# Four chained attention layers: the value bias folded into the values, loads reordered, small-head layers' preparations reordered

## The chip, the cores and the metric

One core of a Trainium2 chip. The metric is device time in microseconds of one launch; lower is better. PE is TensorE (matmul), DVE VectorE, ACT ScalarE, POOL GpSimd, SP SyncE, which here only issues loads.

## The reference, cut to what matters

All in float32, batch 4, width 256. Layer 0 is two cross-attention blocks with 16 heads of 128 and 256 keys plus one learned bias token, and an MLP; layers 1 to 3 have 16, 16 and 32 heads of width 16, 16 and 8. The change's numbers turn on layer 0's block:

```python
kh = (kv_in @ wk + bk).reshape(b, t, H, K)
vh = (kv_in @ wv + bv).reshape(b, t, H, K)
kh = jnp.concatenate([kh, jnp.broadcast_to(bias_k, (b, 1, H, K))], axis=1)
vh = jnp.concatenate([vh, jnp.broadcast_to(bias_v, (b, 1, H, K))], axis=1)
weights = jax.nn.softmax(jnp.einsum('bqhk,bthk->bhqt', qh, kh) / scale, axis=-1)
ctx = jnp.einsum('bhqt,bthk->bqhk', weights, vh).reshape(b, q_len, H * K)
x = res + ctx @ wo + bo
```

## The kernel before

Accuracy of float32 comes from splitting each operand into a high and a low fp32r part: a product is three matmuls (`mm3`, lines 113 to 117). A float32 tile in PSUM or in a staging buffer is therefore always drained twice: ACT writes the rounded high part, DVE subtracts it from the source and writes the low part (names in h and l: QTh, QTl, Vh, Vl, PTh, PTl, OTh, OTl; the key tile KT holds both).

Layer 0's attention is one loop of 128 head steps t (2 blocks x 4 batches x 16 heads) and four more that drain it; each engine has its own function with the same loop (`attn_pe`, `attn_act`, `attn_dve`, `attn_pool`, `attn_sp`), and semaphore counts join them. An engine works strictly in the order that its function writes. In step t TensorE does the scores of t, the queries and keys of t+1, the values of t (two steps fill one PSUM bank, VB, which is drained every odd step), the output product ("project") of t-4, probabilities times values ("attend") of t-3, and the transposes of the probabilities ("turn_p") of t-2. ACT drains queries and keys of t+1 (lines 821, 822), takes the exponentials E of t (831), copies values (838), heads (848) and turned probabilities (843). DVE takes maxima (931), the low parts of queries and keys (938, 940), of values (947), heads (963) and probabilities (958), the reciprocals of the sums (954) and, once per 16 steps, the layer norm of a later batch (154, 917, 924). POOL copies the bias token's key column (1068), scales E by the reciprocals (1078), and once per 16 steps adds the output bias (1061) and takes an rsqrt (142, 144).

Weights and context come as 256 KB pieces that SP loads into four staging slots in one order; each is split into high (ACT, lines 294 and 296) and low (DVE, lines 305 and 308) in fixed steps: two per step at t = 0 to 14, 55 to 70 and 119 to 130 (`pieces_at`). A slot is loaded again when its low part is done.

The value bias: since a head's weights sum to 1 over keys and bias token, bv and bias_v enter the block's output as 17 rows (16 heads and a constant) that depend only on the bias token's weight. POOL gathers these weights in a tile pb (line 1076); TensorE turns pb once per batch (`turn_pb`, line 749), multiplies the 17 bias rows with the output weights once per block (`value_biases`, 48 matmuls, at t = 15 and 79; its operands BVh and BVl are made on DVE at t = 1 and 50; the result is Cst), and adds pb times Cst to the batch's output bank as its last term (`close`, line 757).

Layers 1 to 3 (`heads_pe` and its siblings) run steps of their own. What a step does beside the scores stands in tables: IN_LAYER says in which step of a batch the next batch's turned tokens (t), keys (k), queries (q) and values (v) are prepared, IN_MLP in which step of the MLP ahead of the layer the first batch's are, HELD the order in which they take a shared bank, and NEXT_NORMS the norms for the MLP that follows. Finished queries and keys go through DMAs into the tiles Q and K (line 1898 reads them). POOL turns the score maxima into two parts np (lines 2117 to 2119), which TensorE transposes (line 1966). `keep_busy` puts spare matmuls into the steps' thin places.

Of the kernel before, what the change touches and what calls it, by code (L numbers as in the profile page):

```python
# [89 lines left out]


# [186 lines left out]
def piece_act(c, k):  # L278
# [30 lines left out]


# [101 lines left out]
def mlp_pe(c, s, prev, nxt):  # L412
# [23 lines left out]
    def fc2(i):  # L436
# [3 lines left out]
        w.wait_ge(S["dve_split"], chunk_done(cb, f // 2))  # L440
# [138 lines left out]
def mlp_end(c, w, m):  # L579
# [27 lines left out]
class Attn:  # L607
    def __init__(self, c, sb):
# [14 lines left out]
        self.accB, self.S0, self.S1, self.QKB, self.VB, self.PTB, self.OTB, self.MISC = c.B  # L623


def attn_sp(c, s):
# [5 lines left out]

    load_x(0)
# [7 lines left out]
    for k in range(4, 40):  # L641
        piece_sp(c, k)
    w.wait_ge(S["pool_xb"], 4)
    sp.dma_start(s.bo[:], dram["rows"][ROWS["bo1"]]).then_inc(S["ld_bo"], 16)
    for k in range(40, 92):
        piece_sp(c, k)


def attn_pe(c, s, nxt):
    S, pe, w = c.S, c.pe, c.pe_w  # L650

    def warm(n):
        for _ in range(n):
            pe.matmul(s.QKB[:, 0:256], c.units[:, 0:128], c.units[:], start=True, stop=True)

    def turn_x(n):
# [4 lines left out]
        w.wait_ge(S["act_pbT"], n - 1)  # L661
        w.wait_ge(S["act_cst"], (n + 2) // 4)
        turn4(pe, s.MISC, s.scr["xn"], c.ident).then_inc(S["pe_hT"])

    def queries_keys(i):
# [4 lines left out]
        w.wait_ge(S["dve_split"], chunk_done(ch, 1))  # L670
        w.wait_ge(S["dve_split"], ctx_done(b // 2))
        w.wait_ge(S["dve_hlo"], n + 1)
        w.wait_ge(S["dve_kl"], i)
        for d in range(2):
            at = d * 256 + o
            mm3(pe, s.QKB[:, 0:256], W[:, at:at + 128], W[:, CH + at:CH + at + 128],
                c.hTh[:, d, x], c.hTl[:, d, x], d == 0, d == 1)
        for d in range(2):
# [5 lines left out]
    def values(i):  # L684
# [3 lines left out]
        w.wait_ge(S["dve_split"], chunk_done(8 * a + p, 2))  # L688
# [39 lines left out]
    def project(i):  # L728
# [13 lines left out]
    def turn_pb(n):
        w.wait_ge(S["pool_p"], 16 * n + 16)
        w.wait_ge(S["dve_hf"], min(n + 2, 8))
        w.wait_ge(S["act_cst"], n // 4 + 1)
        if n == 7:
            w.wait_ge(S["m_hf"], 2)
        for t in range(2):
            m = pe.transpose(s.MISC[0:32, t * 128:t * 128 + 128], s.pb[:, n % 2, t, :], c.ident[:])
        m.then_inc(S["pe_pbT"])  # L750

    def close(n):

        w.wait_ge(S["act_pbT"], n + 1)
        w.wait_ge(S["act_cst"], n // 4 + 1)
        for t in range(2):
            m = pe.matmul(s.accB[:, t * 256:t * 256 + 256], s.pbT[:, t * 128:t * 128 + 128], s.Cst[:],
                          start=False, stop=True, skip_group_check=True)
        m.then_inc(S["pe_close"])

    def value_biases(a):
        w.wait_ge(S["dve_bv"], a + 1)
        w.wait_ge(S["dve_split"], chunk_done(8 * a + 7, 3))
        w.wait_ge(S["dve_hf"], 4 * a + 2)
# [1555 lines left out]
```

## Time and profile before

| | us |
|---|---|
| median of 2 runs | 1389.22 |
| their range | 1387.95 to 1390.49 |
| the profiled execution | 1371.31 |
| its span | 1370.0 |
| busy in the span: PE, DVE, ACT, POOL | 1298.7, 908.5, 741.3, 533.7 |

The profiled execution was one of its own and took less than the runs that were timed. Its rows give start and length of each instruction; busy times are summed by engine. Matmuls overlap: each row shows some 0.28 us, while the starts lie closer together, so a TensorE row's price is the distance of starts. "Idle before" is the time that an engine had nothing to do ahead of the row, and behind the arrow stands what released it. PEclk is the clock that TensorE was granted, as a share of 2.4 GHz.

### The profile page before, as it was taken

How to read it: one execution, taken by the hardware profiler on the slowest of the kernel's cores; microseconds unless marked ns; L12 is line 12 of the kernel's file. 1: busy time of each engine (PE TensorE's matmuls, PEld its weight loads, DVE VectorE, ACT ScalarE, POOL GpSimd, SP SyncE). 2: the span in 40 equal slices, each digit the busy share in tenths (PEclk: the TensorE clock that was granted, in tenths of full speed). 3: DMA queues.
4: the chain of work that ended last, by engine and by line, in shares of the span. 5: the costliest groups of instructions: out<-in, count | busy, mean ns of one | idle time of the engine just before them, and what ended most of it. 6: DMA issues, size and time to landing. Idle time of an engine off the chain costs nothing. (4 is left out here: it accounts for less than half of the span.)

```text
span 1370.0 us, 27559 instructions
## 1 busy us (share of the span) xinstructions
PE 1298.7 (95%) x10251; PEld 1090.6 (80%) x10251; DVE 908.5 (66%) x2345; ACT 741.3 (54%) x1825; POOL 533.7 (39%) x994
## 2 busy tenths in 40 slices
PE   6999999999999999999898988889999989999997
PEld 6999999999999999999785645865655577666664
DVE  6876767678865766678656674646667375556653
ACT  5865656667765666667324554225565532444453
POOL 3544544455543544455414332313233132223322
PEclk9999999999999999999998989989999998999999
DMA  5320000013300000003112101021221021111000
GB/s 173 107 71 1 1 1 2 5 47 108 94 1 1 2 2 1 2 19 113 37 47 69 54 26 47 25 74 52 76 52 22 23 72 47 41 49 45 18 11 17
DMA packets 44150, 56.72 MB, mean 41 GB/s; under 512 B 10032, under 2 KB 24432, under 8 KB 44016
## 3 DMA queue, kind: packets, MB, share of 16 engines
q1 hardware_dynamic: 38896, 54.40, 13.0%
q8 instruction: 81, 1.33, 0.4%
q0 software_dynamic: 5120, 0.56, 0.3%
q14 instruction: 53, 0.43, 0.1%
HBM read 32.68 MB, written 1.05 MB: 25 GB/s over the span
## 5 line engine op out<-in xcount | busy, mean ns | idle before, releaser
L2015 ACT ACTIVATE PT<-bank 128x512 f32<-128x512 f32 x320 | 184.5, 596 | 177.4 <-PE bank L1911 91.5
L1078 POOL TENSOR_SCALAR E<-E,rl 128x256 f32<-128x256 f32 x256 | 237.5, 939 | 0.0
L2127 POOL DMA_DIRECT2D Q<-rows x160 | 90.0, 564 | 240.2 <-ACT rows L2029 234.0
L1076 POOL TENSOR_TENSOR pb<-E,rl 128x2 f32<-128x2 f32 x128 | 34.2, 267 | 326.8 <-DVE rl L954 326.8
L821 ACT ACTIVATE QTh<-bank,bqs 128x256 fp32r<-128x256 f32 x128 | 60.7, 474 | 182.1 <-PE bank L117 182.1
L2087 DVE CUSTOM_DVE_ANT_0 Em<-bank,M 128x256 bf16<-128x256 f32 x256 | 95.1, 419 | 71.9 <-issue 35.4
L1911 PE MATMUL bank<-Q,K 51*128 51x256 f32 (+1 forms) x640 | 130.5, 318 | 0.4 <-ACT PT L2015 0.3
L831 ACT ACTIVATE E<-bank,nm 128x257 f32<-128x257 f32 x256 | 119.3, 480 | 3.1 <-DVE nm L931 3.1
L938 DVE SCALAR_TENSOR_TENSOR QTl<-bank,bqs,QTh 128x256 fp32r<-128x256 f32 x128 | 61.7, 482 | 84.8 <-ACT KT L822 84.0
L2081 DVE TENSOR_REDUCE nm<-bank 128x1 f32<-128x512 f32 x128 | 86.5, 687 | 42.6 <-PE bank L1894 41.3
L931 DVE TENSOR_REDUCE nm<-bank 128x1 f32<-128x257 f32 x256 | 95.3, 413 | 10.5 <-PE bank L117 10.5
L1958 PE MATMUL bank<-PT,V 128*32 128x256 f32 x1280 | 97.4, 398 | 2.1 <-ACT PT L2015 2.1
L958 DVE TENSOR_TENSOR PTl<-bank,PTh 128x512 fp32r<-128x512 f32 x128 | 87.5, 684 | 10.9 <-ACT PTh L843 10.4
L115 PE MATMUL bank<-KT,QTh 128*128 128x258 f32 x256 | 83.2, 325 | 9.5 <-DVE KT L940 5.1
L1911 PEld LDWEIGHTS bank<-Q,K 51*128 51x128 f32 (+1 forms) x640 | 81.7, 188 | 12.3 <-issue 9.3
L1898 PE MATMUL bank<-K,Q 24*128 24x256 f32 (+1 forms) x384 | 75.0, 340 | 10.8 <-DVE nm L2087 7.1
L1898 PEld LDWEIGHTS bank<-K,Q 24*128 24x128 f32 (+1 forms) x384 | 45.4, 192 | 48.6 <-issue 27.8
L487 ACT ACTIVATE G<-bank,cols 128x512 f32<-128x512 f32 x48 | 32.9, 688 | 86.3 <-PE bank L117 86.2
L843 ACT CAST PTh<-bank 128x512 fp32r<-128x512 f32 x128 | 75.9, 593 | 6.4
L713 PE MATMUL bank<-ident,E 128*128 128x128 f32 x512 | 76.7, 272 | 0.0
L115 PE MATMUL bank<-PTh,Vh 128*128 128x256 f32 x256 | 74.1, 290 | 0.0
L116 PE MATMUL bank<-KT,QTh 128*128 128x258 f32 x256 | 73.2, 286 | 0.0
(486 smaller groups left out, 4501.6 us busy)
## 6 DMA issues: line engine op xcount, KB each, us to landing
stage<-in_wts SPq DMA_DIRECT2D x99, 256.0 KB, 2.9
Q<-stage SPq DMA_DIRECT2D x72, 128.0 KB
K<-stage SPq DMA_DIRECT2D x48, 128.0 KB
K<-xh SPq DMA_DIRECT2D x16, 128.0 KB, 2.9
Q<-rows POOLq DMA_DIRECT2D x96, 4.0 KB, 1.7
K<-stage SPq DMA_DIRECT2D x24, 64.0 KB
X<-in_x SPq DMA_DIRECT2D x4, 256.0 KB, 5.7
stage<-in_ctx SPq DMA_DIRECT2D x4, 256.0 KB, 3.3
```

The costliest lines, as they stand in the source:

```text
L115: pe.matmul(o, wh, xh, start=first, stop=False, skip_group_check=skip)
L831: m = act.activation(s.E[:, i % 3, t, 0:257], bank[:, 0:257], ACT.Exp, bias=s.nm[:, r, t:t + 1], accum_out=s.ls[:, r, t:t + 1])
L931: dve.tensor_reduce(s.nm[:, r, t:t + 1], bank[:, 0:257], AX.X, ALU.max, negate=True).then_inc(S["dve_max"])
L958: dve.tensor_tensor(s.PTl[:], s.PTB[:].rearrange("p (a b) -> p a b", a=2), f32(s.PTh[:]), ALU.subtract).then_inc(S["dve_pt"])
L1078: m = pool.tensor_scalar(s.E[:, i % 3, t, 0:256], s.E[:, i % 3, t, 0:256], s.rl[:, r, t:t + 1], None, ALU.mult)
L1898: z = pe.matmul(s.SB[y][:, 256 * e:256 * e + 256], s.Q[r][at, q, 128 * e:128 * e + 128], s.K[r][at, q // s.rp, :], start=True, stop=True)
L1911: z = pe.matmul(s.STB[y][:, 256 * e:256 * e + 256], s.K[r][at, q // s.rp, o:o + 128], s.Q[r][at, q, :], start=l != 3 or e == 0, stop=l != ...
L1958: z = pe.matmul(s.OB[32 * q:32 * q + 32, 0:256], s.V[b % s.NV][:, k, (4 * g + q) // s.rep, :], s.PT[(i0 + q) % s.NPT][:, k, :], start=k == ...
L2015: act.activation(s.PT[i % s.NPT][:, 2 * u:2 * u + 2, :].rearrange("p a b -> p (a b)"), s.STB[y][:], ACT.Exp).then_inc(S["t_ex"])
L2081: dve.tensor_reduce(nm[:, u:u + 1], s.SB[y][:], AX.X, ALU.max, negate=True).then_inc(S["t_mx"])
L2087: dve.tensor_tensor_reduce(out=s.Em[:, (2 * i + e) % 4], in0=s.SB[y][:, e * 256:e * 256 + 256], in1=s.M3[:, j, e, :], scale=-1.0, scalar=3 ...
L2127: pool.dma_start(f32(s.Q[b % s.NR][at:at + 2, pair:pair + n, :]), f32(s.rows[4 * n * y:4 * n * y + 4 * n, g % 2, :])).then_inc(S[f"dma_row ...
```

## The change

In layer 0 the values become V + (bv - bias_v): SP loads both rows for a pair of heads into a new tile U, POOL subtracts, DVE adds the difference to the values in their PSUM bank before ACT and DVE drain them; bias_v is added to the head's output as a column where it is drained. All of pb, pbT, BVh, BVl, Cst, `turn_pb`, `value_biases` and `close` go. TensorE now does values after attend, and the drain of a pair of values moves to the start of the next even step. Of the 103 low parts of pieces, 42 go to POOL. The loads at the start are reordered, the norm of the first batch goes ahead of the first piece, the first queries wait only for the query part of their weights, and some spare matmuls stand in the first three steps. In layer 1 the preparations go in the order turn, keys, queries, values; statistics and norm of the next batch move into steps 12 and 14 of the batch before; in layers 1 to 3 POOL does its preparations and the norms' rsqrt a step later, ACT writes its rows of ones behind the preparations, and `keep_busy` covers the same columns with half as many, wider matmuls.

```diff
+ON_POOL = set(range(9, 92, 2))
+def split_done(S, w, n):
+    on_pool = sum(k in ON_POOL for k in range(n))
+    w.wait_ge(S["dve_split"], n - on_pool)
+    if on_pool:
+        w.wait_ge(S["pool_split"], on_pool)
...
+def piece_pool(c, k):
+    S, w = c.S, c.pool_w
+    src, hi, lo, scale = piece_parts(c, k)
+    w.wait_ge(S["act_split"], k + 1)
+    c.pool.tensor_tensor(lo, src, f32(hi), ALU.subtract).then_inc(S["pool_split"])
...
     load_x(0)
+    piece_sp(c, 0)
     sp.dma_start(c.ident[:], dram["ident"]).then_inc(S["ld_ident"], 16)
+    piece_sp(c, 1)
     sp.dma_start(c.cols[:], dram["cols"]).then_inc(S["ld_cols"], 16)
-    for k in range(4):
+    for k in range(2, 4):
+        piece_sp(c, k)
+    value_rows(0)
+    value_rows(1)
+    for k in range(4, 11):
         piece_sp(c, k)
     sp.dma_start(s.bo[:], dram["rows"][ROWS["bo0"]]).then_inc(S["ld_bo"], 16)
-    for b in range(1, NB):
-        load_x(b)
...
+    for t in range(NI + 4):
+        for place in range(2):
+            for k in pieces_at(t, place):
+                if k + 4 < 92:
+                    piece_sp(c, k + 4)
+        if t % 2 == 0 and t // 2 + 2 < NI // 2:
+            value_rows(t // 2 + 2)
+        if t in (1, 3, 5):
+            load_x(t // 2 + 1)
...
-        w.wait_ge(S["dve_split"], chunk_done(ch, 1))
-        w.wait_ge(S["dve_split"], ctx_done(b // 2))
+        split_done(S, w, chunk_done(ch, 0))
...
     w.wait_ge(S["units"], 1)
-    warm(28)
+    warm(30, s.QKB)
     turn_x(0)
-    warm(25)
+    warm(34, s.QKB)
     queries_keys(0)
+    warm(18, s.OTB)
     for t in range(NI + 4):
...
+        if t >= 4:
+            project(t - 4)
+        if 3 <= t < NI + 3:
+            attend(t - 3)
         if t < NI:
             values(t)
-        if t >= 4:
-            project(t - 4)
-            if (t - 4) % 16 == 15:
-                close((t - 4) // 16)
-            if (t - 3) % 16 == 15:
-                turn_pb((t - 3) // 16)
-        if 3 <= t < NI + 3:
-            attend(t - 3)
+        if t < 3:
+            warm((14, 14, 10)[t], s.OTB)
         if 2 <= t < NI + 2:
             turn_p(t - 2)
...
-        if t % 64 == 15:
-            value_biases(t // 64)
...
-        act.copy(s.OTh[:], s.OTB[:, 0:256]).then_inc(S["act_ot"])
+        act.activation(s.OTh[:], s.OTB[:, 0:256], ACT.Identity, bias=c.col("bias_v", a, h)).then_inc(S["act_ot"])
...
+        if t % 2 == 0 and 0 < t <= NI:
+            values(t // 2 - 1)
...
+    def values_less(m):
+        vb = s.VB[:].rearrange("p (a b) -> p a b", a=2)
+        w.wait_ge(S["pe_v"], m + 1)
+        w.wait_ge(S["pool_u"], m + 1)
+        dve.tensor_tensor(vb, vb, s.U[:, m % 3, 0].unsqueeze(1).broadcast_to([128, 2, 256]), ALU.add
+                          ).then_inc(S["dve_vb"])
...
-        dve.tensor_tensor(s.OTl[:], s.OTB[:, 0:256], f32(s.OTh[:]), ALU.subtract).then_inc(S["dve_ot"])
+        dve.scalar_tensor_tensor(out=s.OTl[:], in0=s.OTB[:, 0:256], scalar=c.col("bias_v", a, h), in1=f32(s.OTh[:]),
+                                 op0=ALU.add, op1=ALU.subtract).then_inc(S["dve_ot"])
...
     stats(0)
+    norm(0)
     piece_dve(c, 0)
-    norm(0)
-    piece_dve(c, 1)
...
+        if t % 2 == 0 and 0 < t <= NI:
+            values(t // 2 - 1)
         for k in pieces_at(t, 0):
-            piece_dve(c, k)
+            if k not in ON_POOL:
+                piece_dve(c, k)
         if t + 1 < NI:
             queries_keys(t + 1)
         if t < NI:
             if t % 2 == 1:
-                values(t)
+                values_less(t // 2)
             sums(t)
...
-        pool.tensor_tensor(s.pb[:, n % 2, :, h], s.E[:, i % 3, :, 256], s.rl[:, r, :], ALU.mult)
...
     for t in range(NI + 4):
         if t + 1 < NI:
             key_column(t + 1)
+        for place in range(2):
+            for k in pieces_at(t, place):
+                if k in ON_POOL:
+                    piece_pool(c, k)
         if t < NI:
             probs(t)
+        if t % 2 == 0 and t // 2 + 1 < NI // 2:
+            value_rows(t // 2 + 1)
...
-              13: ["q_out"]},
+              13: ["q_out", "stats+"], 14: ["norm+"]},
...
-IN_LAYER = {1: {0: ["mask", "k0", "stats"], 1: ["k1", "kh"], 2: ["kl", "norm"], 3: ["k_out", "maskrow"],
-                4: ["turn", "scale", "mask_out"], 5: ["v0", "th"], 6: ["v1", "va", "tl"], 8: ["q0"], 9: ["q1", "qh"],
-                10: ["ql"], 11: ["q_out"]},
+IN_LAYER = {1: {0: ["mask", "turn", "scale"], 1: ["th"], 2: ["tl", "k0"], 3: ["k1", "kh", "maskrow"],
+                4: ["kl", "k_out"], 5: ["q0", "mask_out"], 6: ["q1", "qh"], 7: ["ql", "q_out"], 9: ["v0"],
+                10: ["v1", "va"], 12: ["stats+"], 14: ["norm+"]},
...
-HELD = {1: ("kvtq", "ktvq"), 2: ("kvtqxw", "tqkxvw"), 3: ("kvtq", "tqkv")}
+HELD = {1: ("kvtq", "tkqv"), 2: ("kvtqxw", "tqkxvw"), 3: ("kvtq", "tqkv")}
...
-        for _ in range(4 if start or end else 2):
-            pe.matmul(s.OB[:, 0:256], c.units[:, 0:128], c.units[:], start=True, stop=True)
+        for _ in range(2 if start or end else 1):
+            pe.matmul(s.OB[:].rearrange("p (a b) -> p a b", a=2), c.units[:, 0:128],
+                      c.units[:].unsqueeze(1).broadcast_to([128, 2, 256]), start=True, stop=True)
...
-                    w.wait_ge(S["lq"] if l == 1 else S["v1"], 4)
+                    w.wait_ge(S["v0"] if l == 1 else S["v1"], 4)
...
-        b, steps = s.preps(n - 1)
+        b, steps = s.preps(n - 2)
         for x in steps:
             heads_prep_pool(c, s, b, x)
...
-        for b, x in s.norms(n - 1):
+        for b, x in s.norms(n - 2):
             if x == "stats":
                 mlp_rsqrt(c, nxt, b)
```

## Rows read from the trace of the kernel before

**Rows 1.** Windows: us, busy of PE, PEld, DVE, ACT, POOL, granted clock, DMA share, GB/s.

```profile
15.80:35.90 20.10, 15.39 (x111) 14.80 (x111) 15.87 (x36) 12.55 (x36) 7.61 (x12) 0.92 0.44 132
35.90:644.60 608.70, 605.77 (x5096) 603.40 (x5095) 444.85 (x1087) 397.04 (x1134) 297.38 (x526) 1.00 0.10 31
644.60:660.10 15.50, 11.37 (x87) 10.20 (x86) 12.16 (x23) 10.43 (x24) 5.10 (x5) 1.00 0.32 101
...
719.20:841.90 122.70, 110.99 (x852) 68.89 (x853) 72.64 (x145) 61.83 (x121) 39.95 (x85) 0.90 0.14 42
```

**Rows 2.** Waits of TensorE, 15 to 660 us: in total, times, longest.

```profile
PE bank L115 <- DVE KT L940: 5.1, 5, 2.2
PE bank L115 <- DVE OTl L963: 4.1, 4, 2.0
PE bank L115 <- ACT E L831: 2.4, 2, 1.2
PE bank L115 <- issue: 2.0, 2, 1.0
```

**Rows 3.** Timeline of TensorE, a plain odd step: start, us, engine, line, operation.

```profile
202.43 0.37 PE L115 MATMUL bank<-KT,QTh 128*128 128x258 f32 x1
...
207.18 0.36 PE L115 MATMUL bank<-KT,QTh 128*128 128x258 f32 x1
```

**Rows 4.** Timeline of TensorE at the first block's bias product.

```profile
94.91 0.36 PE L115 MATMUL bank<-W0x,BVh 128*128 128x256 f32 x1
...
100.68 0.28 PE L115 MATMUL bank<-KT,QTh 128*128 128x258 f32 x1
```

**Rows 5.** Timeline of TensorE at a batch's close.

```profile
118.65 1.03 PE L757 MATMUL bank<-Cst,pbT 128*128 128x256 f32 x4
```

**Rows 6.** Timeline of DVE, the same plain step.

```profile
207.15 0.69 DVE L947 TENSOR_TENSOR Vl<-bank,Vh 128x512 fp32r<-128x512 f32 x1 [0.51 <-ACT Vh L838]
...
207.83 0.40 DVE L963 TENSOR_TENSOR OTl<-bank,OTh 128x256 fp32r<-128x256 f32 x1
208.15 0.68 DVE L958 TENSOR_TENSOR PTl<-bank,PTh 128x512 fp32r<-128x512 f32 x1
208.75 0.74 DVE L931 TENSOR_REDUCE nm<-bank 128x1 f32<-128x257 f32 x2
210.50 0.48 DVE L938 SCALAR_TENSOR_TENSOR QTl<-bank,bqs,QTh 128x256 fp32r<-128x256 f32 x1 [1.00 <-ACT KT L822]
```

**Rows 7.** Timeline of TensorE, two steps that were late: idle before, releaser.

```profile
30.31 0.39 PE L115 MATMUL bank<-KT,QTh 128*128 128x258 f32 x1 [2.24 <-DVE KT L940]
...
319.77 0.36 PE L115 MATMUL bank<-KT,QTh 128*128 128x258 f32 x1 [1.00 <-issue]
```

**Rows 8.** Timeline of DVE and TensorE at the start.

```profile
6.92 0.69 DVE L308 TENSOR_TENSOR CTl<-stage,CTh 128x512 fp32r<-128x512 f32 x1 [2.34 <-ACT CTh L296]
...
9.60 0.99 DVE L917 TENSOR_SCALAR xn<-bank,cols 128x256 f32<-128x256 f32 x2
...
12.24 0.36 PE L115 MATMUL bank<-hTh,W0x 128*128 128x256 f32 x1 [0.55 <-DVE hTl L924]
```

**Rows 9.** Groups on POOL, 120 to 270 us; durations of line 1061 (min/median/max).

```profile
L1078 POOL TENSOR_SCALAR E<-E,rl 128x256 f32<-128x256 f32 x64 | 58.9, 932 | 0.0
...
L1061 POOL TENSOR_TENSOR X<-X,bo x16: 717/738/1103, 9.5 to 555.8; 128x256 f32<-128x256 f32 x16
```

**Rows 10.** Waits of TensorE in layer 1, 719.2 to 841.9 us.

```profile
PE bank L1966 <- POOL np L2119: 3.0, 2, 1.8
PE bank L1898 <- issue: 2.5, 2, 1.9
PE bank L168 <- DVE xn L154: 1.6, 2, 1.3
...
PE bank L1898 <- DMA Q<-stage: 1.0, 1, 1.0
PE bank L115 <- DVE xn L1594: 0.7, 1, 0.7
```

More of the change, by code:

```diff
@@ L738, in project @@
                     s.OTl[:, t * 128:t * 128 + 128], W[:, o:o + 256], W[:, CH + o:CH + o + 256],
-                    h == 0 and t == 0, False, skip=True)
+                    h == 0 and t == 0, h == 15, skip=True)
         m.then_inc(S["pe_w"])
[L742 to L764, printed above, removed]
-        w.wait_ge(S["act_pbT"], 4 * a)
-        for h in range(16):
-            W, o = c.W[h // 2], 1536 + (h % 2) * 256
-            m = mm3(pe, s.MISC[:, 0:256], s.BVh[:, 17 * h:17 * h + 128], s.BVl[:, 17 * h:17 * h + 128],
-                    W[:, o:o + 256], W[:, CH + o:CH + o + 256], h == 0, h == 15)
-        m.then_inc(S["pe_cst"])
     w.wait_ge(S["units"], 1)
-    warm(28)
+    warm(30, s.QKB)
     turn_x(0)
-    warm(25)
+    warm(34, s.QKB)
     queries_keys(0)
+    warm(18, s.OTB)
     for t in range(NI + 4):
@@ L833, in exps, with values @@
         m.then_inc(S["act_exp"])
-    def values(i):
-        w.wait_ge(S["pe_v"], i // 2 + 1)
-        w.wait_ge(S["pe_o"], i - 3)
-        act.copy(s.Vh[:, (i // 2) % 2], s.VB[:]).then_inc(S["act_v"])
+    def values(m):
+        w.wait_ge(S["dve_vb"], m + 1)
+        w.wait_ge(S["pe_o"], 2 * m - 2)
+        act.copy(s.Vh[:, m % 2], s.VB[:]).then_inc(S["act_v"])
     def probs(i):
@@ L847, in heads_out @@
         w.wait_ge(S["pe_w"], i)
[L848 to L861 removed]
+        a, b, h = dec(i)
+        act.activation(s.OTh[:], s.OTB[:, 0:256], ACT.Identity, bias=c.col("bias_v", a, h)).then_inc(S["act_ot"])
+    for k in range(2):
         piece_act(c, k)
     tokens_high(0)
+    for k in range(2, 4):
+        piece_act(c, k)
     queries_keys(0)
@@ L1003, in attn_dve @@
         dve.tensor_scalar(s.bqs[:, a, :], c.col("bq", a, 0, 16), SC, None, ALU.mult).then_inc(S["dve_bqs"])
-    piece_dve(c, 2)
     scaled(0)
-    piece_dve(c, 3)
+    piece_dve(c, 1)
     tokens_low(0)
+    for k in range(2, 4):
+        piece_dve(c, k)
     key_biases(0)
@@ L1021, in attn_dve @@
             if t % 2 == 1:
-                values(t)
+                values_less(t // 2)
             sums(t)
         for k in pieces_at(t, 1):
-            piece_dve(c, k)
+            if k not in ON_POOL:
+                piece_dve(c, k)
         if t >= 4 and (t - 4) % 16 == 15:
@@ L1554, in heads_prep_dve @@
     S, dve, w, l, d, nh = c.S, c.dve, c.dve_w, s.l, s.d, s.nh
+    if x in ("stats+", "norm+"):
+        if b + 1 == NB:
+            return
+        b, x = b + 1, x[:-1]
     j, Xb, hTh, hTl = b % 2, c.X[:, 2 * b:2 * b + 2, :], c.hTh[:, :, 0:256], c.hTl[:, :, 0:256]
@@ L2043, in heads_act @@
             heads_prep_act(c, s, b, x)
+        tile, b = ONES_AT[l].get(n, ("", 0))
+        if tile == "q":
+            ones_queries(c, s, b)
+        if tile == "v":
+            ones_values(c, s, b)
         b, steps = s.posts_at(n - 1)
@@ L2284, in layouts @@
     cs += [pc(dh(A["L2_xattn_q_b"], 16)), pc(dh(kvb[0::2], 16))]
+    vrows = np.stack([np.concatenate([A[f"L0_xattn_{n}{a}"].reshape(8, 256) for n in ("bv", "bias_v")], 1)
+                      for a in (1, 2)]).reshape(16, 512)
+    vrows = np.ascontiguousarray(np.broadcast_to(vrows[:, None, :], (16, 128, 512)))
     kb = np.zeros((128, 2), np.float32)
```

126 lines of the change are left out of this document (47 added, 79 removed).

## The prediction

> **What bounds the kernel now.** I read the busy time of each engine by stage first, then TensorE's waits in the attention, then one head step row by row, then what else stands in the steps. In [rows 1] the reader is to see that layer 0's attention, 35.90 to 644.60, is a TensorE stage: 605.77 of 608.70 us busy at a granted clock of 1.00, that is 2.4 GHz, while DVE has 444.85, ACT 397.04 and POOL 297.38. So there a matmul taken away is time taken away, and work given to another engine costs nothing until that engine is late. Before it (15.80 to 35.90) and behind it (644.60 to 660.10) TensorE is idle 4.7 and 4.1 us. Layer 1 (719.20 to 841.90) is idle 11.7 of 122.70 us, at a mean clock of 0.90. TensorE's waits from 15 to 660 are [rows 2]: 5.1 us for the keys, 4.1 for the heads' low parts, 2.4 for exponentials, 2.0 "issue".
>
> One odd head step stands in [rows 3]: scores begin at 202.43 and again at 207.18, 4.75 us later; by the mean over the plain steps I take 4.72. Between them stand 40 matmuls, some 0.119 us apart: 6 for scores, 12 for the next queries and keys, 6 each for values, project and attend, and 4 turns; that order is the kernel's. 128 x 4.72 is 604; the rest of the stage is what I call extras below.
>
> The profiled execution took 1371.31 us, 1370.0 of it the span, and the median of the two runs shown is 1389.22, 18 us more. I work out a difference in the profile and take it from the median: nothing in the sum scales with the execution.
>
> **Part by part.**
>
> (a) Value bias. The bias product of a block disappears: its first matmul starts at 94.91 and the next scores at 100.68 [rows 4], so 5.77 each and 11.5 for two. The four records that close a batch are 1.03 us [rows 5] and hold back what follows by some 0.9; the two small transposes ahead of them are two matmul places, 0.24. Seven of the eight batches close in the loop: 7 x 1.14 = 8.0. The eighth is in the tail, 1.0 there. All of it is on the bound engine and nothing takes its place on TensorE: U is subtracted on POOL, added on DVE.
>
> What is added: 64 in-place additions on DVE, 128x512 in PSUM. No such operation stands in the trace. The nearest is the value split [rows 6] (at 207.15), which also reads a 128x512 bank and an SBUF tile: 0.69 us, which I take. Ends: 0.48, one of 128x256 out of a bank (210.50), and 0.99, a 128x512 made of two passes [rows 8] (9.60). Not below nothing, as it is one more instruction. Mean DVE load is 444.85/608.70 x 9.44 = 6.9 us per pair of steps; one addition makes it 7.6 of 9.44. So it's not load but the chain that decides, and that goes as follows, counted from the scores of an odd step. With values behind attend they end 36 matmuls on, at some 4.39 (4.75 less the turns). DVE, some 0.2 later: addition 4.59 to 5.28; then in the spacing of [rows 6] (OTl to PTl 0.32, PTl to maxima 0.60, maxima to their end 0.66) OTl, PTl and maxima until 6.98, then the value split until 7.67. ACT's own copy of the values needs the addition only, 5.3 to 5.9, well ahead. The next values matmul comes 30 matmuls into the even step, at 4.72 + 3.7 = 8.42; with the signal there are 0.66 us in hand. So a plain pair waits for nothing. With the addition at 0.99 there are still 0.36 in hand, at 0.48 there are 0.87.
>
> Where the cover is thin: in the 21 pairs with weight pieces (t up to 14, 55 to 70, 119 to 130) DVE still has half of the splits, and I put 0.15 us of wait on each, 3.2; in the seven or eight steps with a norm's statistics the split is some 0.3 late, 2.1. New waits 5.3. Old waits that go: the 2.0 "issue" (one is the 1.00 at 319.77 [rows 7], where POOL's key column stands behind the output bias) and the 0.9 that is left of the keys' 5.1 once 2.24 and 1.94 at the start are taken off: 2.9. Net +2.4. The bias columns added in the heads' eviction make DVE's 0.40 a 0.48 [rows 6] (207.83 and 210.50), ACT's likewise; both lie beside TensorE.
>
> (b) 42 of the lo splits go to POOL, two per pair of steps, each a 128x512 subtraction. POOL's nearest row is its 128x256 addition, 0.738 in the middle and 1.103 at most [rows 9]; doubled, 1.48 to 2.2. I take 1.48, as most of the 16 lie at the lower end. POOL's mean load per pair is 297.38/64.5 = 4.6; with two splits (2.96) and one U subtraction (0.74) 8.3 of 9.44: it fits. At the upper end, 4.6 + 4.4 + 1.1 = 10.1, it is 0.66 over, 14 us in 21 pairs. Below: it could give back the 3.2 us of waits above. Taken: 0, as the load fits. The Trainium skill ("Perfetto Trace Analysis", Optimizing Scalar/DVE Operations) speaks against this part: GpSimd and DVE share an SBUF read port, so that moving work between the two might not help. The trace agrees in part: POOL's scaling has a mean of 932 ns in the steps without pieces [rows 9], and the additions spread up to 1.5 times. By that rule this part returns nothing and stretches DVE's remaining work, and the sum would be that of the rival "port" below, -24 in place of -31.
>
> (c) Order of loads at the start. The first query matmul is at 12.24 behind the low tokens on DVE [rows 8], and those stand behind four weight and context splits of some 0.69 each (6.92 is the first). With the norm ahead of the pieces, two or three of these are passed, but the keys then wait for the pieces; I take 1.6 us, ends 0 and 2.5. The value-bias preparation on DVE is most of what holds the third step, 2.24 us at 30.31 [rows 7]. It goes; the waits for E in the first two steps, 2.4 in all [rows 2], were in part for splits ahead of ACT's exponentials. Together I take 2.8 of 4.6 there; ends 1 and 4.6. SP now has U rows and x between the pieces: 64 more DMAs, spread two steps apart, at a DMA share of 0.10 in the loop [rows 1].
>
> Tail: 4.1 us of waits for OTl [rows 2], where DVE splits pieces ahead of the heads. One of two on POOL halves a little: 0.6; with the close's 1.0, 1.6.
>
> (d) Layer 1. Its waits of [rows 10] are 3.0 for maxima parts on POOL (held behind a rsqrt that waits for DVE's statistics), 2.5 "issue" and 1.0 for the queries' DMAs, 1.6 for normalized tokens, 0.7 for v0's: 8.8 in all. Statistics a step apart and POOL two steps behind take away the cause of the first, the queries leaving at step 7 rather than 11 that of the 3.5, the norm in the batch before that of the 1.6. I take 7, as values now come last and wait nearer to attend; ends 0 and 8.8. For keep_busy, which puts the same columns in half as many matmuls, I take 0. Layer 2 has two of the POOL waits, some 0.7 each; 1.
>
> Sum: -1.6 -2.8 -11.5 -8.0 +2.4 -1.6 -7 -1 = -31.1. The profile would come to 1340, the runs to 1389.2 - 31.1 = **1358**.
>
> **The rivals.**
>
> Port and new waits: the splits on POOL don't make DVE lighter, DVE's and POOL's rows stretch beside each other, and the weight stages pay about 7 us more (half of the 14 above): 1365. For it: the scatter up to 1.103. Against: only 21 of 64 pairs have it.
>
> Layer 1 returns nothing: the waits are replaced by ones for v0's or the last prep, 1389.2 - 24 = 1365. For it: every prep still has the same work on the same engines. Against: the waits of [rows 10] each have one named releaser that moves.
>
> Clock: layer 1's mean clock of 0.90, between 1.00 and the lower level's 0.50 (1.2 GHz), puts some 0.2 x 122.7 = 24 us at the lower level. If the idle stretches that go are what precedes the falls, up to half of 24 comes back, and the 7 are whole 8.8: -14 more at most, I put 9: 1349. For it: the attention, idle 0.5%, has 1.00. Against: 11.7 idle us are only partly removed.
>
> Slower: the value bank decides. TensorE's values wait for the split of the pair before, in each of 64 pairs. In hand are 0.66 us; each us of delay beyond costs 64. From 0.66 + 31/64 = 1.15 us of delay the whole gain is gone; an in-place addition in PSUM of 2.0 us (1.3 above my value) would cost 0.65 x 64 = 41: 1399; from 1.6 us of delay on it is over 1417. For it: no row shows an operation that writes the bank it reads. Against: the dearest comparable row is 0.99.
>
> **How the numbers follow.** Forecast 0.54 (own range 1349 to 1364: terms between -25 and -40), port 0.15, layer 1 nothing 0.13, clock 0.11, slower 0.07. A change of about 2%, 27.8 us, is what a measurement of this kernel can tell from none: 1361.4 is the border. Of the forecast 0.41 lie below it, the clock's 0.11 all, of the two at 1365 0.04: faster 0.56. Of the slower case 0.03 lie above 1417; the same is the rest, 0.41. The range: from 1342, a clock gain with all terms at their better ends, to 1378, both 1365 rivals together (1372) with the start's 4.4 halved and some 4 us more of new waits; the slower case and the far ends are left out.
>
> **What would show it.** Right: no value-bias matmuls and no 5 us gap between scores at t=15 and 79; plain head steps still 4.72; TensorE's rows for values with no wait on Vl in plain pairs; the addition near 0.69 us and the POOL split near 1.48; layer 1 shorter by 7 at a like clock. Wrong: plain odd or even steps longer than 4.8 (the bank), head steps with pieces longer by over 0.3 (port), layer 1's waits under new names, or the clock row of layer 1 moved by over 0.04 either way.

## The result, and the profile after

The changed kernel takes 1332.16 us (median of 11 runs, 1328.33 to 1335.36), the kernel before 1384.66 us (10 runs, 1377.26 to 1393.0): a ratio of 0.9618, interval 0.9587 to 0.9649. The forecast was 1358, its range 1342 to 1378: faster as forecast, by 52 us where 31 were forecast, and outside the range. The kernel before spreads from 1363 to 1395 us over all its executions in this document, the longer ones at a lower granted clock (0.981 at a span of 1363.3, 0.953 at 1393.0), and ratios and intervals leave out its slow executions while medians leave out none. The profiled execution of the changed kernel has a span of 1331.2 us, so the two profiles are 38.8 us apart, and the medians 52.5. Both differences need an account.

By stage, from TensorE's first row of one stage to the first of the next (us, forecast beside it):

| stage | before | after | change | forecast |
|---|---|---|---|---|
| to the first scores | 15.8 | 14.5 | -1.3 | -1.6 |
| first four steps | 20.0 | 22.9 | +2.9 | -2.8 |
| steps 4 to 127 | 608.8 | 589.9 | -18.9 | -17.1 |
| tail | 15.5 | 14.3 | -1.2 | -1.6 |
| MLP 0 | 57.6 | 58.0 | +0.3 | 0 |
| layer 1 with its MLP | 190.1 | 175.5 | -14.6 | -7 |
| layer 2 | 183.5 | 174.6 | -8.8 | -1 |
| MLP 2 | 61.6 | 61.4 | -0.2 | 0 |
| layer 3 | 217.1 | 220.2 | +3.1 | 0 |

The windows of the changed kernel that answer to [rows 1]; columns as there:

```profile
14.50:37.40 22.90, 19.46 (x149) 18.30 (x149) 13.17 (x30) 12.42 (x35) 12.95 (x17) 0.93 0.49 143
37.40:627.30 589.90, 587.73 (x4957) 584.82 (x4957) 467.99 (x1110) 401.42 (x1125) 358.61 (x496) 1.00 0.20 60
627.30:641.90 14.60, 10.88 (x82) 9.76 (x81) 10.30 (x20) 10.42 (x23) 10.58 (x9) 1.00 0.36 106
701.00:808.20 107.20, 101.45 (x792) 58.66 (x792) 70.25 (x139) 61.19 (x122) 39.49 (x83) 1.00 0.15 48
```

The second row is still a TensorE stage, idle 2.2 us, and shorter by what TensorE no longer does; DVE and POOL carry more than before without holding it up. In the last row, layer 1, the clock is 1.00, the upper level of 2.4 GHz, where [rows 1] had 0.90, and of the 15.5 us that the layer lost 9.5 are busy time.

TensorE's waits in layer 0, which answer to [rows 2]:

```profile
PE bank L125 <- DVE OTl L960: 3.7, 4, 1.6
PE bank L125 <- issue: 3.3, 1, 3.3
PE bank L125 <- DVE Vl L943: 1.8, 3, 0.7
PE bank L125 <- DVE KT L929: 0.2, 1, 0.2
```

The waits for E and all but 0.2 of those for the keys are gone, and the value split costs 1.8 us in three places, as the chain of the prediction had it in kind. New is one wait of 3.3. Its place is the second step's scores, in the timelines of TensorE and POOL (start, us, engine, line, operation, idle before):

```profile
22.43 0.35 PE L125 MATMUL bank<-KT,QTh 128*128 128x258 f32 x1 [3.25 <-issue]
...
20.79 1.40 POOL L1046 TENSOR_TENSOR X<-X,bo 128x256 f32<-128x256 f32 x2 [8.27 <-DMA bo<-in_rows]
22.14 0.19 POOL L1053 CAST KT<-BK 128x4 fp32r<-128x4 f32 x1
```

POOL waits until 20.79 for the output-bias rows, whose load now stands behind piece 10, and the second key column comes behind that addition: TensorE's 22.43 follows it at once.

A plain odd step's DVE rows, which answer to [rows 6]:

```profile
200.41 0.70 DVE L938 TENSOR_TENSOR bank<-bank,U 128x512 f32<-128x512 f32 x1 [0.38 <-PE bank L127]
...
201.09 0.46 DVE L960 SCALAR_TENSOR_TENSOR OTl<-bank,cols,OTh 128x256 fp32r<-128x256 f32 x1
201.47 0.69 DVE L954 TENSOR_TENSOR PTl<-bank,PTh 128x512 fp32r<-128x512 f32 x1
202.08 0.75 DVE L920 TENSOR_REDUCE nm<-bank 128x1 f32<-128x257 f32 x2
202.74 0.68 DVE L943 TENSOR_TENSOR Vl<-bank,Vh 128x512 fp32r<-128x512 f32 x1
```

The in-place addition takes 0.70, and the value split ends at 203.42, 7.55 behind the step's scores at 195.87; the next values start at 204.22 (rows below). 0.80 us are in hand, some 0.7 after a signal of some 0.1, where the prediction had 0.66. And the sixteenth step, where the bias product stood, is a plain one, 4.70 us from scores to scores:

```profile
195.87 0.36 PE L125 MATMUL bank<-KT,QTh 128*128 128x258 f32 x1
...
204.22 0.28 PE L125 MATMUL bank<-W3x,CTh 128*128 128x256 f32 x1
...
91.45 0.36 PE L125 MATMUL bank<-KT,QTh 128*128 128x258 f32 x1
...
96.15 0.37 PE L125 MATMUL bank<-KT,QTh 128*128 128x258 f32 x1
```

### The profile page after: what moved, and what is told of

Read it like the earlier page. It is cut to its first block and busy times, and to the rows that moved or that the text cites. A ratio compares the mean times of both kernels' runs of the same rounds, so it can differ in the third digit from the quotient of the medians.

```text
span 1331.2 us, 27184 instructions
## 1 busy us (share of the span) xinstructions
PE 1279.5 (96%) x10005; PEld 1063.2 (80%) x10005; DVE 926.0 (70%) x2357; ACT 744.4 (56%) x1815; POOL 604.9 (45%) x969
## 3 DMA queue, kind: packets, MB, share of 16 engines
q8 instruction: 79, 1.29, 0.4%
## 5 line engine op out<-in xcount | busy, mean ns | idle before, releaser
L1063 POOL TENSOR_SCALAR E<-E,rl 128x256 f32<-128x256 f32 x256 | 243.1, 960 | 210.9 <-DVE rl L950 210.9
L1910 PEld LDWEIGHTS bank<-Q,K 51*128 51x128 f32 (+1 forms) x640 | 80.9, 188 | 14.3 <-issue 11.7
L528 DVE CAST GH<-G 128x512 fp32r<-128x512 f32 x48 | 28.8, 600 | 65.4 <-ACT G L503 65.4
L127 PE MATMUL bank<-KT,QTl 128*128 128x258 f32 x256 | 72.3, 282 | 0.0
```

What stands on the lines that cost most here:

```text
L1063: m = pool.tensor_scalar(s.E[:, i % 3, t, 0:256], s.E[:, i % 3, t, 0:256], s.rl[:, r, t:t + 1], None, ALU.mult)
L1910: z = pe.matmul(s.STB[y][:, 256 * e:256 * e + 256], s.K[r][at, q // s.rp, o:o + 128], s.Q[r][at, q, :], start=l != 3 or e == 0, stop=l != ...
```

## The experiments

The theory after the result: layer 0 went as forecast but for its first four steps, and the rest came from TensorE's clock, since short waits in the small-head layers of the kernel before are followed by stretches at the lower level, 1.2 GHz, which the changed preparations avoid. The main rival: the waits alone, or chance from one execution to the next. Times of layer 1 with its MLP and of layer 2, with TensorE's mean clock, come from one profile of each kernel; the medians from all its runs. Medians of separate sets of runs can be a few us apart without a change: the kernel before came to 1376.87 to 1386.23 in them, the changed one to 1332.16 and 1332.70.

| kernel | steps 4 to 127 | layer 1 with MLP, clock | layer 2, clock | median |
|---|---|---|---|---|
| before, profile shown ahead | 608.8 | 190.1, 0.93 | 183.5, 0.97 | 1384.66 |
| before_again | 608.8 | 207.6, 0.82 | 188.0, 0.95 | 1386.23 |
| before_new_prep | 608.9 | 175.7, 0.98 | 178.2, 0.97 | 1354.92 |
| before_pool_far | 608.8 | 182.8, 0.97 | 182.2, 0.97 | 1368.25 |
| changed | 589.9 | 175.5, 0.98 | 174.6, 1.00 | 1332.16 |
| after_old_prep | 589.8 | 201.3, 0.85 | 184.1, 0.96 | 1362.03 |
| after_pool_near | 589.9 | 196.5, 0.89 | 175.9, 1.00 | 1357.90 |
| after_pool_near_filled | 589.9 | 183.7, 0.97 | 177.7, 0.99 | 1339.83 |
| after_old_order | 589.8 | 181.1, 0.98 | 174.6, 1.00 | 1339.46 |
| after_old_ones | 589.9 | 177.2, 0.97 | 186.6, 0.95 | 1342.73 |
| after_old_spare | 589.8 | 175.7, 0.98 | 174.8, 1.00 | 1329.87 |
| after_dve_splits | 594.9 | 175.3, 0.98 | 174.6, 1.00 | 1338.54 |
| after_two_passes | 612.8 | 175.9, 0.98 | 174.6, 1.00 | 1355.91 |
| after_again | 589.8 | 175.3, 0.98 | 174.6, 1.00 | 1332.70 |
| after_bias_later | 589.8 | 175.6, 0.98 | 178.3, 0.97 | 1327.22 |
| after_bias_later_again | 589.8 | 177.3, 0.97 | 174.6, 1.00 | 1329.10 |

**The kernel before once more** (no edit).

> The kernel before, unchanged, run several times with clock and span for each. Theory (clock): its profile, 1370.0 us at a clock of 0.976, was one of its quicker executions, as its timed runs lie at 1377 to 1393; further runs show spans that grow as the mean clock falls, near 1380 to 1390 at 0.96 to 0.97, and a new profile shows stretches at a lower clock in layers 1 and 2 that the changed kernel doesn't have. Rival (no clock): the mean clock is the same 0.976 within 0.002 at 1385, and the further 14 us stand in waits or in the start.

Its ten runs took 1364.66 to 1392.38 us (ratio 0.9986, 0.9919 to 1.0054), and the profile has a span of 1391.1 at a clock of 0.953. Windows of that execution, layer 1 with its MLP and layer 2:

```profile
719.00:926.60 207.60, 190.42 (x1237) 131.95 (x1236) 116.84 (x221) 81.28 (x152) 60.11 (x104) 0.82 0.14 44
926.60:1114.60 188.00, 180.51 (x1404) 105.06 (x1403) 113.20 (x203) 102.45 (x204) 61.47 (x142) 0.95 0.16 42
```

The same 1237 matmuls of layer 1 with its MLP that took 190.1 us at 0.93 took 207.6 at 0.82 (and 201.3 at 0.85 in after_old_prep, whose preparations are the same), while steps 4 to 127 agree within 0.1. What varies is the clock of the small-head layers, and hardly the waits: behind the same wait of TensorE the lower clock lasts longer in one execution than in the other. First the profile shown ahead, then this one, the wait and windows of 10 us about it:

```profile
743.65 0.35 PE L1898 MATMUL bank<-K,Q 49*128 49x256 f32 x1 [1.87 <-issue]
740.00:750.00 10.00, 8.13 (x60) 5.34 (x62) 5.42 (x12) 4.47 (x10) 2.52 (x7) 0.83 0.21 53
750.00:760.00 10.00, 8.88 (x79) 5.69 (x80) 7.28 (x15) 5.16 (x11) 5.44 (x11) 1.00 0.26 84
...
742.67 0.55 PE L1898 MATMUL bank<-K,Q 49*128 49x256 f32 x1 [1.82 <-issue]
740.00:750.00 10.00, 8.18 (x44) 5.31 (x43) 4.34 (x10) 3.83 (x9) 2.41 (x6) 0.62 0.14 32
750.00:760.00 10.00, 10.00 (x55) 6.05 (x52) 5.02 (x10) 3.41 (x7) 5.16 (x9) 0.50 0.26 82
760.00:770.00 10.00, 10.00 (x55) 6.11 (x55) 4.67 (x9) 3.74 (x8) 0.66 (x4) 0.52 0.03 9
```

**The small-head layers' part alone, and without it.** On the kernel before, and undone from the changed one:

```diff
+IN_LAYER = {1: {0: ["mask", "turn", "scale"], 1: ["th"], 2: ["tl", "k0"], 3: ["k1", "kh", "maskrow"],
...
+HELD = {1: ("kvtq", "tkqv"), 2: ("kvtqxw", "tqkxvw"), 3: ("kvtq", "tqkv")}
...
+ONES_AT = {1: {0: ("q", 1), 3: ("v", 1), 10: ("q", 2), 12: ("v", 2)}, 2: {2: ("q", 1), 4: ("v", 1)}, 3: {1: ("v", 1)}}
...
+        b, steps = s.preps(n - 2)
```

with the spare matmuls, the statistics and the norms' rsqrt that belong to them.

> The kernel before with the small-head layers' part of the change alone (order of preparations, statistics a batch ahead, POOL a step later, rows of ones, wider spare matmuls). Theory (clock): layer 1 comes down to some 107 us at a clock of 1.00 and layer 2 to some 174, so the whole is 22 to 35 us faster than before (ratio 0.975 to 0.984). Rival (waits alone, as forecast): layer 1 loses 7 to 9 us and the clock there stays near 0.90; 8 us in all, ratio 0.994.

Ratio 0.9821 (0.9742 to 0.99); the median is 30 us below that of the kernel before beside it, 1384.9, and layer 1 with its MLP 175.7, as in the changed kernel. Layer 2 came to 178.2 at 0.97 and not to the theory's 174.

> The changed kernel with the small-head layers as they were before; layer 0 is the changed one. Theory (clock): 18 to 22 us faster than before, all of it in layer 0 (ratio 0.984 to 0.987), and layer 1 is again some 120 us with stretches at the lower clock. Rival (the gain in layer 1 comes with the layer 0 part, not with the preparations): ratio 0.97 or less, and layer 1 near 107 us.

Ratio 0.9871 (0.9756 to 0.9986); layer 1 with its MLP goes back to 201.3. So the gain in those layers belongs to that part wherever layer 0 stands: the rival that it comes with layer 0 falls, and so does the forecast of 8 us.

**POOL's place.**

```diff
 def heads_pool(c, s, nxt):
...
-        b, steps = s.preps(n - 2)
+        b, steps = s.preps(n - 1)
...
-        for b, x in s.norms(n - 2):
+        for b, x in s.norms(n - 1):
```

> The changed kernel with POOL's preparations and rsqrts one step behind TensorE's, as before, instead of two. Theory: the wait for the maxima parts on POOL comes back, 3 us in layer 1 and 2 us in layer 2 at most, and with it a fall of the clock behind those waits: 4 to 10 us slower than the changed kernel, most of it in layer 2. Rival (POOL's place is nothing): within 2 us of the changed kernel.

It cost 25 us, several times what either theory said: 1357.90, ratio 0.9849 (0.978 to 0.9917). Layer 1 pays 21 us of it, layer 2 only 1.3. TensorE and POOL around the first wait, then windows of 10 us about it:

```profile
726.56 0.38 PE L1965 MATMUL bank<-ident,np 128*16 128x128 f32 x1 [1.85 <-POOL np L2120]
...
724.96 0.23 POOL L152 TENSOR_SCALAR bnrs<-bnmv 128x2 f32<-128x2 f32 x1 [2.64 <-DVE bnmv L137]
725.27 0.72 POOL L154 TENSOR_TENSOR bnrs<-bnrs,neghalf 128x2 f32<-128x2 f32 x1
725.96 0.19 POOL L2118 CAST np<-nm 128x8 fp32r<-128x8 f32 x1
726.23 0.27 POOL L2120 TENSOR_TENSOR np<-nm,np 128x8 fp32r<-128x8 f32 x1
```

```profile
715.00:725.00 10.00, 9.71 (x54) 5.42 (x53) 7.18 (x16) 6.18 (x9) 2.87 (x7) 1.00 0.31 104
725.00:735.00 10.00, 8.44 (x38) 4.40 (x39) 6.12 (x11) 3.67 (x8) 5.31 (x12) 0.55 0.01 3
735.00:745.00 10.00, 8.89 (x74) 5.58 (x73) 4.72 (x9) 5.20 (x13) 3.12 (x8) 0.94 0.25 82
```

POOL waits 2.64 us for DVE's statistics, the maxima parts stand behind its rsqrt, TensorE is idle 1.85 us, and the granted clock of the 10 us about it is 0.55: 38 matmuls where the following 10 us have 74. There are four such waits in layer 1, 6.7 us together, and layer 1 with its MLP is 21 us longer.

**The same, with the waits filled.** What TensorE does in those four gaps changes; to that end it waits for the bank's reader (t_rows) ahead of the spare matmuls instead of behind the maxima parts:

```diff
-    def turn_maxima(g):
+    def turn_maxima(g, n):
+        w.wait_ge(S["t_rows"], s.o["g"] + g)
+        if l == 1 and n in (14, 30, 50, 58):
+            for _ in range(7):
+                pe.matmul(s.RB[:].rearrange("p (a b) -> p a b", a=2), c.units[:, 0:128],
+                          c.units[:].unsqueeze(1).broadcast_to([128, 2, 256]), start=True, stop=True)
         w.wait_ge(S["t_np"], s.o["g"] + g + 1)
-        w.wait_ge(S["t_rows"], s.o["g"] + g)
```

> The kernel with POOL one step behind again, whose layer 1 with its MLP took 196.4 us where the changed kernel's takes 175.5, with four waits for the maxima parts of 6.7 us together; now with seven spare matmuls of 512 columns, some 1.7 us, ahead of each of those four turns, where TensorE would stand idle. Theory (the four waits bring the clock down, and the lower clock behind them is most of the 21 us): the waits are filled, the clock of layer 1 stays at 1.00 behind them, and layer 1 with its MLP takes 180 to 185 us. Rival (the clock falls for another reason, such as how late POOL's rows land): 190 us or more, clock as low as without the spare matmuls.

1339.83 us, 18 less than unfilled; by the profiles 17 less, 12.8 of them in layer 1 with its MLP; 3.1 came in the MLP ahead of it and 2.9 in layer 3, and 1.8 went in layer 2, none of which the edit touches. The spare matmuls, the turn behind them, and the windows:

```profile
721.70 1.69 PE L1966 MATMUL bank<-units 128*128 128x512 bf16 x7
723.62 0.28 PE L1969 MATMUL bank<-ident,np 128*16 128x128 f32 x1 [0.23 <-POOL np L2124]
...
721.00:731.00 10.00, 9.77 (x74) 5.36 (x74) 7.57 (x16) 5.39 (x12) 6.65 (x14) 1.00 0.02 3
731.00:741.00 10.00, 8.89 (x76) 5.27 (x75) 6.12 (x11) 5.72 (x14) 1.78 (x6) 1.00 0.39 134
```

TensorE gets to the turn no sooner, and the clock stays at 1.00. Of the 21 us, 8.2 are left, a little over the 6.7 of the waits themselves (the layer's first 12 us, ahead of the four waits, have a clock of 0.71 in this profile); the other 13 were the clock. For these four waits this settles the cause. The Trainium skill ("TensorE: Matmul & The Clock Gate", What's actually happening) says that the gate is set by how busy TensorE has been recently, and that slow matmuls vary in number from one run of a kernel to the next; the filled gaps agree with the first (1.00 for 0.55), and the two profiles of the kernel before, in kind, with the second (190.1 and 207.6 us).

**The order in layer 1.**

```diff
+IN_LAYER = {1: {0: ["mask", "k0", "stats"], 1: ["k1", "kh"], 2: ["kl", "norm"], 3: ["k_out", "maskrow"],
+                4: ["turn", "scale", "mask_out"], 5: ["v0", "th"], 6: ["v1", "va", "tl"], 8: ["q0"], 9: ["q1", "qh"],
+                10: ["ql"], 11: ["q_out"]},
...
+HELD = {1: ("kvtq", "ktvq"), 2: ("kvtqxw", "tqkxvw"), 3: ("kvtq", "tqkv")}
```

> The changed kernel with layer 1's preparations in the order and steps of before (keys, turn, values, queries; statistics within the batch); POOL a step later and the wide spare matmuls stay. Theory (it is the order that keeps the clock up in layer 1): layer 1 with its MLP is 190 us or more instead of 175.5, at a mean clock of 0.93 or less, layer 2 stays at 174 to 178; ratio to before 0.972 to 0.98. Rival (the spare matmuls or POOL's step do it): layer 1 with its MLP within 4 us of 175.5.

Ratio 0.973 (0.9644 to 0.9816), 7 us above the changed kernel's median; layer 1 with its MLP 181.1 at an unchanged mean clock of 0.98 and with the same busy time (162.3). Both sides missed: in this profile the order is worth 5.6 us of waits, and the clock holds without it. But the profiled execution took 1333.18; the other three took 1338.90 to 1346.20 at mean clocks down to 0.972, so whether the order also guards the clock there isn't shown.

**POOL's place alone on the kernel before** (the two lines above, the other way round).

> The kernel before with one thing of the change: POOL's preparations and rsqrts in the small-head layers two steps behind instead of one (two lines). Theory (the waits for POOL's maxima parts and the lower clock behind them are most of what the small-head layers lost): layer 1 with its MLP takes 180 to 190 us, where the kernel before took 190 and 208 in its two profiles, layer 2 at most 179; 10 to 20 us faster than before. Rival (in the kernel before other waits of layer 1 hold the clock down too, those for the queries' loads and the normalized tokens, so that POOL alone frees nothing): 195 us or more, and under 6 us in all.

By the ratio, 0.9949 (0.9902 to 0.9996), it gained some 7 us, under the theory's 10 to 20 and hardly above the rival's 6; by the medians, 1368.25 beside 1386.11, 18. Layer 1 with its MLP is at 182.8 and 0.97, inside the theory's 180 to 190 and far from the rival's 195; layer 2 at 182.2 above its 179.

**ACT's rows of ones.** Left for layer 2 was this:

```diff
 def heads_act(c, s, nxt):
...
+        if n in (0, 6) and n // 6 + 1 < s.NV:
+            ones_queries(c, s, n // 6 + 1)
+        if n in (1, 8) and n // 6 + 1 < s.NV:
+            ones_values(c, s, n // 6 + 1)
         b, steps = s.preps(n - 1)
...
-        tile, b = ONES_AT[l].get(n, ("", 0))
```

> The changed kernel with ACT's rows of ones where they were before, ahead of the preparations at the layers' first steps. In both kernels with the old place the trace has one wait of 2.9 us for the first tokens' low part at the start of layer 2, and its clock is 0.96 to 0.97; with the new place neither. Theory (those copies on ACT hold the first turned tokens up, and the wait brings the clock down): the 2.9 us are back, layer 2 takes 182 to 185 us where the changed kernel's takes 174.6; 7 to 12 us slower than the changed kernel in all. Rival (layer 2's gain comes from the spare matmuls' form and POOL's place together): layer 2 within 2 us of 174.6.

1342.73, ratio 0.9689 (0.9617 to 0.976), 10 us above the changed kernel; layer 2 takes 186.6, a little above the theory's 182 to 185. ACT at the start of layer 2, TensorE's wait in the layers, and windows there:

```profile
877.34 1.90 ACT L1335 CAST Q<-units 128x2048 fp32r<-128x2048 bf16 x1 [4.42 <-DVE X L539]
879.15 1.89 ACT L1340 CAST V<-units 128x2048 f32<-128x2048 bf16 x1
880.95 0.58 ACT L1533 CAST hTh<-bank 128x512 fp32r<-128x512 f32 x1
...
PE bank L125 <- DVE hTl L1595: 2.9, 1, 2.9
...
872.40:882.40 10.00, 6.46 (x36) 3.99 (x34) 4.54 (x8) 4.70 (x4) 5.01 (x4) 1.00 0.05 13
882.40:892.40 10.00, 10.00 (x28) 4.72 (x29) 4.49 (x8) 1.09 (x3) 1.31 (x3) 0.52 0.22 74
892.40:902.40 10.00, 10.00 (x28) 4.72 (x28) 3.66 (x7) 1.09 (x3) 1.60 (x4) 0.50 0.27 84
```

Two copies of 1.9 us stand ahead of the first tokens' high part; TensorE waits 2.9 us, and 20 us at the lower clock follow. In the changed kernel the token cast comes first:

```profile
876.53 0.59 ACT L1533 CAST hTh<-bank 128x512 fp32r<-128x512 f32 x1 [4.42 <-DVE X L539]
877.01 1.91 ACT L1335 CAST Q<-units 128x2048 fp32r<-128x2048 bf16 x1
```

**Spare matmuls of the old form.**

```diff
-        for _ in range(2 if start or end else 1):
-            pe.matmul(s.OB[:].rearrange("p (a b) -> p a b", a=2), c.units[:, 0:128],
-                      c.units[:].unsqueeze(1).broadcast_to([128, 2, 256]), start=True, stop=True)
+        for _ in range(4 if start or end else 2):
+            pe.matmul(s.OB[:, 0:256], c.units[:, 0:128], c.units[:], start=True, stop=True)
```

> The changed kernel with the spare matmuls as before, twice as many of half the width. Theory (they cover the same columns and cost nothing): within 2 us of the changed kernel. Rival (the wide ones keep the clock up): stretches at the lower clock in layers 1 or 2 and 5 to 15 us more.

1329.87, ratio 0.9642 (0.9576 to 0.9708), 2.3 us below the changed kernel's median: no loss, as the forecast had it. This profile also has a wait that the clock outlived: TensorE stands idle 2.79 us ahead of the second step's scores, and the first four steps keep a clock of 1.00, where the changed kernel's 3.25 us there went with 0.93.

**Splits on DVE.** `ON_POOL = set()`.

> The changed kernel with all low parts of the weight pieces on DVE, none on POOL. Theory (splits on POOL relieve DVE's chain): in the 21 pairs of steps with pieces DVE has 1.4 us more each and the value split comes late; 10 to 20 us slower than the changed kernel (ratio to before 0.969 to 0.976). Rival (shared port, it doesn't matter where they are): within 3 us of the changed kernel (ratio 0.960 to 0.964).

1338.54, ratio 0.9712 (0.9615 to 0.981); steps 4 to 127 take 594.9, 5.1 more. Between the two: POOL's part is worth some 5 to 6 us. A split takes POOL 1.29 us (medians of 1290 to 1297 ns by tile on line 325, one row up to 1414) where the forecast had 1.48. The Trainium skill ("Perfetto Trace Analysis", Optimizing Scalar/DVE Operations) says that moving work between GpSimd and DVE might not help, as they share a read port; here it helped, by those 5.1 us.

**The chain of the value bank, made longer.**

```diff
+        dve.tensor_scalar(vb, vb, 1.0, None, ALU.mult).then_inc(S["dve_vb0"])
+        w.wait_ge(S["dve_vb0"], m + 1)
         dve.tensor_tensor(vb, vb, s.U[:, m % 3, 0]...
```

> The changed kernel with one more pass of DVE over the values' bank ahead of each addition (a multiplication by 1 in place), some 0.7 us more in the chain to the value split in each of 64 pairs. The trace of the changed kernel has 0.81 us between the split's end and the next values in plain pairs, 0.2 and less in those beside a norm or pieces. Theory (the chain decides, with 0.66 to 0.8 in hand): plain pairs lose 0 to 0.1 us, the tight ones about 0.5; 8 to 18 us in all, and TensorE's waits name the value split. Rival (the chain is looser or DVE catches up within the pair): under 3 us.

1355.91, ratio 0.984 (0.9781 to 0.9898); steps 4 to 127 take 22.9 us more, above the theory's 18. The wait has the name that was expected:

```profile
PE bank L125 <- DVE Vl L945: 14.6, 27, 1.2
```

In steps without pieces most even ones go from 4.71 to 4.81, and those at 4, 8 and 12 of each sixteen pay the whole 0.7. So the rival "the value bank decides" has its place right, and 0.7 us of delay cost 23.

**The output bias out of the way.**

```diff
     value_rows(0)
-    out_bias(0)
...
+        if t == 4:
+            out_bias(0)
```

> The changed kernel with POOL's first output bias moved from ahead of the loop to the end of step 4. In the changed kernel POOL waits there for the bias rows' load, which stands behind piece 10, until 20.8 us, and the second key column stands behind it, so that TensorE waits 3.25 us ahead of the second step's scores. Theory: that wait goes and the stretch at the lower clock behind it with it; the second step's scores come near 19.5 instead of 22.4 and the whole is 3 to 5 us faster than the changed kernel. Rival (the load of the pieces is as late): a wait for a low part of a piece takes its place and under 1 us is gained.

The second step's scores start at 19.09 and the fifth's at 32.6 in place of 37.4; 1327.22 (1320.27 to 1332.67), a ratio to before of 0.9622 (0.9545 to 0.9698). Side by side with the changed kernel:

> The changed kernel once more, unchanged, beside the one with the later output bias on the same chip: its spans vary by the clock granted in layers 2 and 3, 1327 to 1336.

> The changed kernel with POOL's first output bias moved to the end of step 4, again, with more rounds: its first profile showed the fifth step's scores 4.8 us earlier than the changed kernel's, though layers 2 and 3 gave 3.6 us back at a lower clock. Theory: the median is 3 to 6 us below the changed kernel's in this call. Rival (what is gained at the start is lost to the clock in later layers): within 2 us.

1332.7 (1330.5 to 1336.95) and 1329.1 (1326.58 to 1330.48), ratios to before 0.9677 (0.9629 to 0.9725) and 0.9648 (0.9598 to 0.9699): 3.6 us by the medians, within the theory's 3 to 6, with the six runs of the one ending where those of the other begin. The first four steps take 17.9 us at a clock of 1.00 instead of 22.9 at 0.93.

## Why the prediction missed

**Layer 0** went by its own steps, with one exception. The bias product, 11.5 forecast: the two steps are 5.82 and 5.76 shorter, 11.6. The closes in the loop, 8.0 forecast: 7.9. Steps 4 to 127 lost 18.9 where 17.1 was the sum; what is left to new waits over old ones is +0.6, where +2.4 had been set. Addition 0.70 for 0.69, slack 0.7 for 0.66. The chain has a slip: the spacings that it names put the end of the maxima at 6.86, not 6.98, and the end of the split at 7.55, which is where the trace has it. The tail, -1.2 for -1.6.

**The exception** is the first four steps: "together I take 2.8 of 4.6 there", and they came out 2.9 longer. The preparation on DVE and the waits for E did go, but the diff moves the bias rows' load behind piece 10, and POOL's addition stands ahead of the second key column. I counted what the reordered loads pass and not what is passed by them: a miss of 5.7 us, for which the later output bias gave 4.8 back in its first profile; with it the first four steps are 1.9 shorter than before.

**The step that failed** is part (d): "Layer 1 ... I take 7", "Layer 2 ...; 1". They measured 14.6 and 8.8 in the profiles, and the clock row of layer 1 moved from 0.90 to 1.00, one of the prediction's own signs of being wrong. The waits were the right ones and went, but I priced each at its own idle time, with nothing for the clock behind it, and put the clock in a rival of 0.11 that gave at most 14 more in layer 1. The filled gaps show the price, in the changed kernel with POOL's old place: four waits of 6.7 us carried 13 more us of lower clock. The rows of ones weren't in the sum at all; their 2.9 us wait and the lower clock behind it are most of layer 2's gain.

**The second step of that kind** is "nothing in the sum scales with the execution". The profile I worked from, 1371.31, lies 13 us under the median of the kernel before; the changed kernel's is at its median. So the medians moved by 14 us more than the profiles. Layer 1 with its MLP was 190.1 in one profile of the kernel before and 207.6 in the other, with the same waits and a longer stay at the lower clock behind them, and between 175.3 and 177.3 in every profile with the new order, POOL's new place and the new rows of ones. So what was removed is also what varied. Both steps together put the time out of the range: 38.8 us, the difference of the profiles, off the 1389.22 of the forecast would be 1350, and 52.5, that of the medians, 1337; the median of the kernel before came out another 4.6 lower, at 1384.66.

**The rivals.** Clock: right in kind; I put 9 us on it, where layers 1 and 2 lost 15 beyond the 8 of the waits in the profiles, and more by the medians. Port: POOL's scaling did stretch in steps 4 to 14, 1050 ns in the mean for 949 before, but the 7 us that it was to cost didn't come. Layer 1 returns nothing: didn't happen. Slower: the addition was at 0.70, not 2.0; the mechanism is real, by the run with two passes.

What stays open: layer 3 took between 214 and 220 us in the profiles, the longer ones at a lower clock (220.2 at 0.93, 214 at 0.96 to 0.97); no run told what sets it. Nor does a wait's length tell what it costs: in the kernel before a wait of 1.71 us in the MLP of layer 0 (ending at 677.68) is followed by 10 us at 1.00, and in after_bias_later the clock of layer 2 fell to 0.60 over 10 us (from 1011.75) without a wait above 1 us in the layer. That a low stretch has one kind of wait as its cause was shown by filling the gaps for POOL's maxima parts, by undoing alone for the rows of ones, and is only argued for the other waits of the kernel before. Undone one by one, POOL's place, the rows of ones and the order cost 25, 10 and 7 us, and all together 30, so their parts of the gain are not separate sums.

## What to carry to other kernels

Price a wait of TensorE by its idle time and by the clock of the windows behind it: where a profile shows a low clock after a wait of 2 us, the wait can be worth several times its length (here 6.7 us of waits cost 21, and 2.9 cost 12), and one profile may not show it all. An instruction that waits for a slow thing (a rsqrt for statistics, an addition for a load) belongs behind everything short that others need, on the same queue. And when loads are reordered, list who waits for each load that moved back, and what stands behind that waiter.

## What the runs showed of the hardware

- A TensorE wait of 1.85 us went with 10 us at a granted clock of 0.55, and one of 2.9 us was followed by 20 us at 0.50 to 0.52; with 1.69 us of spare matmuls in the first gap the clock stayed at 1.00. After other waits, of 1.71 us in the kernel before and 2.79 us in after_old_spare, it stayed at 1.00 too.
- The same kernel's layer 1 with its MLP, the same 1237 matmuls, took 190.1 and 207.6 us in two executions; the lower clock behind the same wait of 1.8 us lasted less than 10 us in one and some 26 in the other.
- DVE adds an SBUF tile to a 128x512 bank in place in 0.70 us, as fast as a subtraction out of the bank (0.68).
- POOL's subtraction of two 128x512 SBUF tiles took 1.29 us, where DVE's took 0.69 ([rows 8]).
